# A transformer layer with routed experts: VectorE's order at a unit's start, gates and scatters one unit later, a shift moved to VectorE

## The chip, the cores and the metric

The kernel runs on one core of a Trainium2 chip. The metric is device time in microseconds (us), the median of several executions. The engines are TensorE (PE; its weight loads are listed as PEld), VectorE (DVE), ScalarE (ACT), GpSimd (POOL) and SyncE (SP). Each runs its own instructions in program order, and they meet at semaphores.

## The reference

One layer over x of 32 batches x 128 rows x 256 columns: cross attention with 16 heads of 16 columns, then a mixture of 8 experts of which each row takes 2.

```python
x = x + attention(layernorm(x), ctx, ctx, tau, delta, Wq, bq, Wk, bk, Wv, bv, Wo, bo)
    # scores = q.k * tau[b] + delta[b, s];  a = softmax(scores / sqrt(16));  out = (a @ v) @ Wo.T + bo
x = x + ffn(layernorm(x), router_w, w_gate, w_up, w_down)
    # logits = xt @ router_w.T;  g = sigmoid(top 2 logits), divided by their sum + 1e-10
    # out = sum over the two experts of g * ((silu(xt @ w_gate[e]) * (xt @ w_up[e])) @ w_down[e])
```

## The kernel before

**Two parts.** The first part, up to about 430 us, does attention, the second norm and the routing, and scatters every normed row twice into an HBM table, once for each of its experts (`routed_rows`). The second part goes over 72 tiles of 128 rows of that table, expert by expert, and at the end adds the two results of each row to x. The change is in the first part alone.

**Steps.** The first part is a pipeline written out by hand. Each engine has a function `step(it, loc)`, called for every step in order by `attention_blocks`; an iteration `it` has 32 steps (`loc` 0 to 31), the iterations 1 and 2 are a hardware loop, the others are written out. A batch takes 4 steps, a unit (two batches) 8, a group (four batches, the grain of routing and of an expert's weights) 16. The code writes j = loc % 4, s = loc % 8, w = loc % 16. A condition such as `if s == 0` places a piece of work at a step, and the order of the `if`s in `step` is the order of the engine's queue within it. `inside(...)` tells whether the batch, unit or group meant exists.

**VectorE (DVE), the order within a step.** At j = 2: the attention output is added to X1 (L823), then `bn_stats` (L826) and `bn_aggr` (L832) of the second norm into `mv2`. At s = 2: `tokens_low(1)` (L908), the low half of the turned context. At s = 0: `bn_stats` twice (L845) and `bn_aggr` twice (L849), the first norm's statistics of the unit after next. At even steps: the maximum of the scores (L856), which TensorE turns with L1344 and which the next scores wait for. At j = 0: the low half of the turned attention output (L865), which TensorE's projection L1261 waits for. At s = 0: `tokens_low(0)` (L908), the low half of the turned x, which must be out of the PSUM bank before TensorE turns the context into it (L1236). At j = 3: the softmax division into ON (L878, L882). Then the routing, by w: 9, 12, 13 and 14 copy the logits, take the top two and make masks; 15 makes the gates (L946 to L955); 1 makes the slots from ranks and counts (L960 to L970). At s = 3: the QB scaling (L897). fp32 numbers are split into a rounded high half and a low half, three matmuls standing for one exact one.

**GpSimd (POOL).** At j = 2: `rstd2` of the second norm in two operations (L706, L708), then `shift2` = -mean x rstd2 (L711). At w = 2 to 5: the scatters of the group before, two for each of its four batches (L723, `DMA_INDIRECT`). At j = 3: two copies into XP (L732, L733). At s = 0: rstd and shift of the first norm (L742 to L748). At s = 7: the bias added to two batches of X1 (L758). At w = 10 to 15: the low halves of six pieces of the expert weights (L763).

**ScalarE (ACT).** At j = 2, behind the exp (L1060) and the copy of OT (L1085), it makes XP = X1 x rstd2 + shift2 (L1094), which TensorE turns at the next step (L1332) for the logits (L1293). At w = 9 to 14 it makes the high halves of the six weight pieces (L1139). **SyncE (SP)** writes the split weights out at w = 0 and 1, once all six low halves are there, and loads the next raw ones at w = 2 to 4.

**The drain.** Iteration `NIT` is partial: `attention_blocks` ends it at step `SPI // 2 + 6` = 22. Its last scatters, those of group 7, and a table of tiles on DVE come before the second part.

Of the kernel before, what the change touches and what calls it, by code (L numbers as in the profile page):

```python
# [5 lines left out]
F32 = mybir.dt.float32  # L6
# [8 lines left out]
P = 128  # L15
# [3 lines left out]
G = 4  # L19
# [31 lines left out]

SPLIT = ((0, 0), (0, 1), (1, 0))
TABLE = 25


def expert_at(place):
# [9 lines left out]
def build(nc, x, ctx_in, tau, delta, Wq, bq, Wk, bk, Wv, bv, Wo, bo, router, w_gate, w_up, w_down, out):  # L66
# [8 lines left out]
    with ExitStack() as stack:  # L75
# [461 lines left out]
        def pass_waits(eng):  # L537


            eng.sem_inc(waits_met[eng], 1)  # L540
# [17 lines left out]
        def attention_blocks(eng, step):  # L558

            for it, first, end in ((-1, SPI // 2, SPI), (0, 0, SPI)):  # L560
                for loc in range(first, end):
                    step(it, loc)
            with eng.Fori(1, NIT - 1) as it:
                for loc in range(SPI):
                    step(it, loc)
            for it, first, end in ((NIT - 1, 0, SPI), (NIT, 0, SPI // 2 + 6)):
                for loc in range(first, end):
                    step(it, loc)

# [102 lines left out]
        def _(pool):  # L672
# [23 lines left out]
            def step(it, loc):  # L696
                ul, s, j, w = loc // 8, loc % 8, loc % G, loc % 16

                if j == 2:
                    bl = (loc - 10) // G  # L700
                    if inside(it, BPI, bl, NB):
                        pool.wait_ge(ln2_step, it * BPI * 3 + 3 * (bl + 1))
                        if inside(it, BPI, bl - 1, NB):
                            pool.wait_ge(xp_ready, it * BPI + bl)
                        pass_waits(pool)
                        pool.tensor_scalar(rstd2[:, :], mv2[:, 1:2], LN_EPS, None, ALU.add).then_inc(ln2_rstd, 1)  # L706
                        pool.wait_ge(ln2_rstd, it * BPI * 3 + 3 * bl + 1)
                        pool.tensor_tensor(rstd2[:, :], rstd2[:, :], minus_half[:, 0:1], ALU.pow).then_inc(ln2_rstd, 1)  # L708
                        pool.wait_ge(ln2_rstd, it * BPI * 3 + 3 * bl + 2)
                        pass_waits(pool)  # L710
                        pool.tensor_scalar(shift2[:, :], mv2[:, 0:1], rstd2[:, 0:1], -1.0, ALU.mult, ALU.mult  # L711
                                           ).then_inc(ln2_rstd, 1)

                if 2 <= w <= 5:
                    i = w - 2
                    gl = (loc - 34 - i) // 16
                    if inside(it, GPI, gl, NG):
                        bl = RB * gl + i
                        pool.wait_ge(route_step, it * GPI * NR + NR * (gl + 1))
                        pool.wait_ge(xp_copied, it * BPI * 2 + 2 * (bl + 1))  # L720
                        pass_waits(pool)
                        for k in range(2):
                            pool.indirect_dma_start(  # L723
                                routed[:, :], bass.IndirectOffsetOnAxis(ap=slot[:, gl % 2, i, k:k + 1].bitcast(U32), axis=0),
                                XP[:, bl % RING, k, :], None).then_inc(scattered[bl % RING], 16)
# [8 lines left out]
                                         out_rows[:, :].rearrange("p (k b) -> p k b", k=2)[:, :, bass.ds(it * BPI + bl, 1)]  # L734
                                         .rearrange("p k o -> p (k o)")).then_inc(xp_copied, 1)

                if s == 0 and inside(it, UPI, ul + 2, NU):
                    pool.wait_ge(ln1_stats, it * UPI * 4 + 4 * (ul + 3))
                    if inside(it, UPI, ul + 1, NU):
                        pool.wait_ge(xn_ready, it * UPI * UB + UB * (ul + 2))  # L740
# [16 lines left out]
                        xb = X1[:, bass.ds((it * (UPI * UB) + UB * (ul + 2) + b) * D, D)]  # L757
                        pool.tensor_tensor(xb, xb, bo_all[:, :], ALU.add).then_inc(x_biased, 1)  # L758

                if 10 <= w and inside(it, 2, loc // 16, NE):  # L760
                    i = w - 10
                    pool.wait_ge(high_ready, (it * 2 + loc // 16) * 6 + i + 1)
                    pool.tensor_tensor(split_chunk(1, i), w_raw[:, i * CHW:(i + 1) * CHW],  # L763
                                       split_chunk(0, i).bitcast(F32), ALU.subtract).then_inc(low_ready, 1)

# [4 lines left out]
        def _(dve):  # L770
# [34 lines left out]
            def step(it, loc):  # L805
# [28 lines left out]
                if s == 2:  # L834
                    tokens_low(it, ul, 1)

                if s == 0 and inside(it, UPI, ul + 2, NU):
                    dve.wait_ge(x_in[(ul + 2) % 4], it * 16 + 16 * ((ul + 2) // 4 + 1))
                    if inside(it, UPI, ul + 1, NU):
# [7 lines left out]
                    pass_waits(dve)  # L847
                    for b in range(UB):
                        dve.bn_aggr(ln_mv[:, b, :], ln_stats[:, b, :]).then_inc(ln1_stats, 1)  # L849

                if loc % 2 == 0:
                    m = loc // 2
                    if inside(it, PPI, m, NPH):
                        h = m % 2
                        dve.wait_ge(s1_done, 2 * (it * PPI + m + 1))
                        dve.tensor_reduce(NM[:, 2 * h:2 * h + 2, 0:G],  # L856
                                          PS[:, 0:2, :].rearrange("p r (g s) -> p r g s", g=G),
                                          AX.X, ALU.max, negate=True).then_inc(max_found, 1)

                if j == 0:  # L860
                    bl = (loc - 8) // G
                    if inside(it, BPI, bl, NB):
                        dve.wait_ge(ont_high, it * BPI + bl + 1)
                        high, low = (t[:, :, :].rearrange("p k l -> p (k l)") for t in ONT)
                        dve.tensor_tensor(low, bank(7)[:, 0:KC * P], high.bitcast(F32), ALU.subtract  # L865
                                          ).then_inc(ont_ready, 1)

                if s == 0:
                    tokens_low(it, ul, 0)

                if j == 3:
                    bl = (loc - 7) // G
# [36 lines left out]

            def routing(it, loc):  # L910
                w = loc % 16
                if w not in (9, 12, 13, 14, 15, 1):
                    return
                gl = (loc - (32 if w == 1 else 16) - w) // 16
                if not inside(it, GPI, gl, NG):
                    return
                r0 = it * GPI * NR + NR * gl
# [16 lines left out]
                if w == 14:  # L934
# [9 lines left out]
                if w == 15:  # L944
                    dve.wait_ge(gate_exp, it * GPI + gl + 1)
                    route(13, dve.tensor_scalar(gp[:, :, :], ge[:, :, :], 1.0, None, ALU.add))  # L946
                    dve.wait_ge(route_step, r0 + 13)
                    route(14, dve.reciprocal(gs[:, :, :], gp[:, :, :]))
                    dve.wait_ge(route_step, r0 + 14)
                    route(15, dve.scalar_tensor_tensor(out=gsum[:, :], in0=gs[:, :, 0], scalar=1e-10,  # L950
                                                       in1=gs[:, :, 1], op0=ALU.add, op1=ALU.add))
                    dve.wait_ge(route_step, r0 + 15)
                    route(16, dve.reciprocal(grec[:, :], gsum[:, :]))
                    dve.wait_ge(route_step, r0 + 16)
                    route(17, dve.tensor_tensor(XP[:, old[0]:old[0] + RB, :, D], gs[:, :, :],  # L955
                                                grec[:, :].unsqueeze(2).to_broadcast([P, RB, 2]), ALU.mult))
                if w == 1:
                    dve.wait_ge(rank_done, it * GPI + gl + 1)
                    dve.wait_ge(route_step, r0 + 17)
                    route(18, dve.tensor_tensor(rank[:, :, :], bank(6)[:, RK:RK + RB * NE].rearrange("p (b e) -> p b e", e=NE),  # L960
                                                counts[:, :].unsqueeze(1).to_broadcast([P, RB, NE]), ALU.add))
                    dve.wait_ge(route_step, r0 + 18)
                    route(19, dve.tensor_tensor(counts[:, :], bank(6)[:, CN:CN + NE], counts[:, :], ALU.add))
                    route(20, dve.tensor_tensor(rsel[:, :, :, :], M[:, :, :, :],
                                                rank[:, :, :].unsqueeze(2).to_broadcast([P, RB, 2, NE]), ALU.mult))
                    dve.wait_ge(route_step, r0 + 20)
                    route(21, dve.tensor_reduce(slot_f[:, :], rsel[:, :, :, :].rearrange("p b k e -> p (b k) e"),
                                                AX.X, ALU.add))
                    dve.wait_ge(route_step, r0 + 21)
                    route(22, dve.tensor_copy(slot[:, gl % 2, :, :].rearrange("p b k -> p (b k)"), slot_f[:, :]))  # L970

            attention_blocks(dve, step)

# [51 lines left out]
        def _(act):  # L1025
# [7 lines left out]
            def step(it, loc):  # L1033
# [96 lines left out]
                        act.wait_ge(route_step, it * GPI * NR + NR * gl + 5)  # L1130
                        act.activation(ge[:, :, :], mx[:, :, 0:2], ACT.Exp, scale=-1.0).then_inc(gate_exp, 1)

                if 9 <= w < 15 and inside(it, 2, loc // 16, NE):
                    i, n = w - 9, loc // 16
                    if i == 0:
                        act.wait_ge(raw_in, (it * 2 + n) * 48 + 48)
                        if inside(it, 2, n - 1, NE):
# [7 lines left out]
        def _(pe):  # L1145
# [119 lines left out]
            def step(it, loc):  # L1265
# [70 lines left out]
                if loc % 2 == 1:  # L1336
                    m = loc // 2
                    if inside(it, PPI, m, NPH):
                        pe.wait_ge(max_found, it * PPI + m + 1)
                        if w in (9, 1):  # L1340
                            gl = (loc - (16 if w == 9 else 32) - w) // 16
                            if inside(it, GPI, gl, NG):
                                pe.wait_ge(route_step, it * GPI * NR + NR * gl + (1 if w == 9 else 19))
# [33 lines left out]
```

## Time and profile before

| | us |
|---|---|
| median of 3 runs | 834.03 |
| lowest, highest | 831.6, 839.78 |
| the profiled execution | 839.11 |
| its span, first to last instruction | 837.4 |
| TensorE busy | 710.7 (85%) |
| VectorE busy | 429.9 (51%) |
| ScalarE busy | 334.0 (40%) |
| GpSimd busy | 308.3 (37%) |
| mean granted TensorE clock | 0.913 |

The granted clock is a share of TensorE's full 2.4 GHz; 0.50 is its other level, 1.2 GHz. In lines ordered by time, "[2.06 <-DVE W L865]" at a line's end says that the engine had been idle for 2.06 us before it and that the instruction of line 865 on DVE ended this.

### The profile page before, as it was taken

Reading aid. Unit: us, or ns where it says so; the run is one execution under the profiler, and the core shown is the slowest. Engines: PE = TensorE matmul, PEld = TensorE weight load, DVE = VectorE, ACT = ScalarE, POOL = GpSimd, SP = SyncE. Lnnn points to the kernel's source line nnn. Section 1 sums busy time; section 2 is a strip of 40 time slices with the busy share of each in tenths; the row PEclk is TensorE's granted clock in tenths of the full one; section 3 lists DMA queues with packets and bytes.
Section 4 is the critical chain, followed back from the end, with each engine's and each line's share of the span. In section 5 each row is a group of like instructions: output and inputs, shape, how many; then the busy total and the mean of one; then the engine's idle time right before and its main releaser. Section 6 shows DMA issues by size and latency. Waiting matters only on the chain.

```text
span 837.4 us, 21244 instructions
## 1 busy us (share of the span) xinstructions
PE 710.7 (85%) x6795; PEld 618.8 (74%) x6796; DVE 429.9 (51%) x975; ACT 334.0 (40%) x648; POOL 308.3 (37%) x531
## 2 busy tenths in 40 slices
PE   4799998997899999987229999999999999999900
PEld 3688877786787888876128888888888888888800
DVE  4366675766546666845324444444444444444444
ACT  2366666556455666645003322223222223222200
POOL 3134456565546656545531222222222222222200
PEclk9999999898878999987559999999999999999955
DMA  4224353442616243360167151515233511111089
GB/s 134 87 68 175 104 211 120 152 166 99 220 27 219 98 168 125 148 183 2 64 175 291 58 196 59 204 49 191 61 133 122 198 50 52 50 57 40 22 249 352
DMA packets 55690, 108.41 MB, mean 129 GB/s; under 512 B 6709, under 2 KB 43840, under 8 KB 52032
## 3 DMA queue, kind: packets, MB, share of 16 engines
q1 hardware_dynamic: 38144, 80.49, 27.6%
q0 software_dynamic: 6528, 16.86, 5.8%
q10 hardware_dynamic: 10944, 10.04, 4.6%
q8 instruction: 50, 0.82, 0.4%
q14 instruction: 24, 0.20, 0.1%
HBM read 62.18 MB, written 46.24 MB: 129 GB/s over the span
## 4 chain that ended last, share of the span: by engine, by line
PE 73%; issue 7%; DVE 6%; ACT 4%; POOL 4%; SPq 2%; DMA 2%; ACTq 1%; DVEq 0%; POOLq 0%
PE PS L501 24%; PE PS L527 12%; PE PS L1243 5%; PE PS L1183 4%; PE PS L516 4%; PE PS L1217 3%; PE PS L1189 3%; PE PS L1202 3%; POOL routed_rows L723 3%; PE PS L1261 3%; PE PS L1250 2%; PE PS L488 2%; SPq L347 2%; PE PS L1236 2%; PE PS L1286 1%
## 5 line engine op out<-in xcount | busy, mean ns | idle before, releaser
L501 PE MATMUL PS<-W,XST_high 128*128 x576 | 186.6, 405 | 0.0
L372 POOL DMA_INDIRECT expert_rows<-V,META x72 | 70.8, 983 | 278.8 <-DVE V L444 273.9
L429 DVE TENSOR_TENSOR w_raw<-PS,w_raw 128x512 f32<-128x512 f32 x72 | 49.8, 692 | 186.0 <-ACT w_raw L404 186.0
L501 PEld LDWEIGHTS PS<-W,XST_high 128*128 128x128 f32 x576 | 104.0, 190 | 19.2
L501 PE MATMUL PS<-W,XST_low 128*128 x288 | 113.7, 395 | 0.0
L527 PE MATMUL PS<-W,HST_high 128*128 x576 | 111.8, 292 | 0.8 <-DVE V L444 0.8
L404 ACT ACTIVATE w_raw<-PS 128x512 f32<-128x512 f32 x72 | 43.1, 599 | 172.4 <-PE PS L501 172.4
L1060 ACT ACTIVATE AT<-PS,delta_col 128x1024 f32<-128x1024 f32 x64 | 71.4, 1115 | 72.3 <-PE PS L1202 70.4
L856 DVE TENSOR_REDUCE NM<-PS 128x8 f32<-128x1024 f32 x64 | 78.0, 1219 | 29.6 <-PE PS L1195 28.8
L527 PEld LDWEIGHTS PS<-W,HST_high 128*128 128x128 f32 x576 | 88.3, 190 | 1.2 <-issue 1.0
L1183 PE MATMUL PS<-QB,Kt 32*128 32x256 f32 x512 | 79.4, 431 | 4.0 <-issue 4.0
L527 PE MATMUL PS<-W,HST_low 128*128 x288 | 81.2, 282 | 0.0
L1189 PE MATMUL PS<-Kt,QB 32*128 32x128 f32 x1024 | 81.1, 301 | 0.0
L723 POOL DMA_INDIRECT routed_rows<-XP,slot x64 | 63.3, 990 | 27.1 <-issue 19.3
L1189 PEld LDWEIGHTS PS<-Kt,QB 32*128 32x128 f32 x1024 | 68.2, 202 | 0.1
L763 POOL TENSOR_TENSOR W<-w_raw,W 128x512 fp32r<-128x512 f32 x48 | 61.4, 1280 | 15.1 <-ACT W L1139 15.0
L397 ACT ACTIVATE XST_high<-PS 128x256 fp32r<-128x256 f32 x72 | 27.7, 385 | 96.1 <-PE PS L488 95.0
L501 PEld LDWEIGHTS PS<-W,XST_low 128*128 128x128 f32 x288 | 54.6, 190 | 12.3
L1243 PE MATMUL PS<-W 128*128 128x256 f32 x384 | 59.1, 308 | 3.2 <-DVE QB L897 1.8
L1183 PEld LDWEIGHTS PS<-QB,Kt 32*128 32x128 f32 x512 | 47.6, 200 | 15.9 <-issue 14.7
L1243 PEld LDWEIGHTS PS<-W 128*128 128x128 f32 x384 | 52.6, 208 | 7.3 <-issue 3.1
L527 PEld LDWEIGHTS PS<-W,HST_low 128*128 128x128 f32 x288 | 54.4, 189 | 0.0
(165 smaller groups left out, 1319.0 us busy)
## 6 DMA issues: line engine op xcount, KB each, us to landing
split_weights<-W SPq DMA_DIRECT2D x14, 1536.0 KB
W<-split_weights SPq DMA_DIRECT2D x14, 1536.0 KB, 8.8
XP<-routed_rows ACTq DMA_DIRECT2D x72, 129.0 KB, 2.1
W<-expert_rows SPq DMA_DIRECT2D x16, 512.0 KB, 8.8
X<-in_x_dram SPq DMA_DIRECT2D x16, 256.0 KB, 3.4
CTX<-in_ctx_dram SPq DMA_DIRECT2D x16, 256.0 KB, 3.2
w_raw<-in_L_ffn_w_gate_dram SPq DMA_DIRECT2D x8, 512.0 KB
w_raw<-in_L_ffn_w_up_dram SPq DMA_DIRECT2D x8, 512.0 KB
```

Of the source, the lines that this page charges most:

```text
L372: pool.indirect_dma_start(expert_out[:, :], bass.IndirectOffsetOnAxis(ap=META[:, t % TPI, 1:2].bitcast(U32), axis=0), YS[:, t % TPI, :], N ...
L404: act.activation(SG[:, t % 2, :], bank(2 * (t % 2)), ACT.Silu).then_inc(silu_ready, 1)
L429: dve.tensor_tensor(HS[:, t % 2, :], bank(2 * (t % 2) + 1), SG[:, t % 2, :], ALU.mult).then_inc(h_ready, 1)
L501: ins = pe.matmul(bank(2 * (t % 2) + n), XST[a][:, t % 2, k * P:(k + 1) * P], W[:, bass.ds(w0 + (b * EW + (2 * k + n) * F), F)], start=(k ...
L527: ins = pe.matmul(bank(6)[:, 0:D], HST[a][:, t % 2, c * P:(c + 1) * P], W[:, bass.ds(w0 + (b * EW + GUW + c * D), D)], start=(c == 0 and i ...
L723: pool.indirect_dma_start(routed[:, :], bass.IndirectOffsetOnAxis(ap=slot[:, gl % 2, i, k:k + 1].bitcast(U32), axis=0), XP[:, bl % RING, k ...
L763: pool.tensor_tensor(split_chunk(1, i), w_raw[:, i * CHW:(i + 1) * CHW], split_chunk(0, i).bitcast(F32), ALU.subtract).then_inc(low_ready, 1)
L856: dve.tensor_reduce(NM[:, 2 * h:2 * h + 2, 0:G], PS[:, 0:2, :].rearrange("p r (g s) -> p r g s", g=G), AX.X, ALU.max, negate=True).then_in ...
L1060: act.activation(AT[:, (m - 1) % 2, :, :].rearrange("p r t -> p (r t)"), PS[:, 2:4, :].rearrange("p r t -> p (r t)"), ACT.Exp, scale=SCALE ...
L1183: pe.matmul(bank(2 + r)[:, 2 * c * P:2 * (c + 1) * P].rearrange("p (n l) -> p n l", n=2), Kt[group(m - 1, r), ou, c, ot], QB[group(m - 1, ...
L1189: pe.matmul(bank(r)[:, (2 * c + n) * P:(2 * c + n + 1) * P], QB[group(m, r), nu, c, n, nt], Kt[group(m, r), nu, c, nt], start=(c == 0 and ...
L1243: ins = pe.matmul(bank(5)[:, c * UT:(c + 1) * UT], wt[a][:, k, c * P:(c + 1) * P], src[b][:, k, :], start=(k == 0 and i == 0), stop=(k == ...
```

## The change

- DVE: at a step with s = 0 the order becomes maximum, low half of the attention output, `tokens_low(0)`, and only then the first norm's statistics. At j = 2 `shift2` is made on DVE, behind the maximum, once POOL has `rstd2`.
- DVE's routing: the gates go from w = 15 to w = 4 of the next group's steps, and so behind the slots of w = 1; the step numbers that others wait for change with them.
- POOL: no `shift2`; the scatters go from w = 2 to 5 to w = 6 to 9; the first norm's rstd from s = 0 to s = 1; the six low halves of the weights from w = 10 to 15 to w = 9, 11, 12, 13, 15 and 0.
- ACT: the six high halves from w = 9 to 14 to w = 8, 9, 11, 12, 13 and 15.
- The drain has four more steps, to 26, for the later scatters.

In the diff the hunks of POOL come first, then DVE's `shift2` and its routing, then ACT. Cut from it: on DVE the maximum, the low half and `tokens_low(0)`, taken away unchanged from behind the statistics and put ahead of them, and the routing operations moved between w = 15, 1 and 4.

```diff
+HIGH_AT = (8, 9, 11, 12, 13, 15)
+LOW_AT = (9, 11, 12, 13, 15, 0)
...
-            for it, first, end in ((NIT - 1, 0, SPI), (NIT, 0, SPI // 2 + 6)):
+            for it, first, end in ((NIT - 1, 0, SPI), (NIT, 0, SPI // 2 + 10)):
...
-                        pool.wait_ge(ln2_rstd, it * BPI * 3 + 3 * bl + 2)
-                        pass_waits(pool)
-                        pool.tensor_scalar(shift2[:, :], mv2[:, 0:1], rstd2[:, 0:1], -1.0, ALU.mult, ALU.mult
-                                           ).then_inc(ln2_rstd, 1)
-
-                if 2 <= w <= 5:
-                    i = w - 2
-                    gl = (loc - 34 - i) // 16
+
+                if 6 <= w <= 9:
+                    i = w - 6
+                    gl = (loc - 38 - i) // 16
...
-                if s == 0 and inside(it, UPI, ul + 2, NU):
+                if s == 1 and inside(it, UPI, ul + 2, NU):
                     pool.wait_ge(ln1_stats, it * UPI * 4 + 4 * (ul + 3))
...
-                if 10 <= w and inside(it, 2, loc // 16, NE):
-                    i = w - 10
-                    pool.wait_ge(high_ready, (it * 2 + loc // 16) * 6 + i + 1)
+                n = loc // 16 - (w == 0)
+                if w in LOW_AT and inside(it, 2, n, NE):
+                    i = LOW_AT.index(w)
+                    pool.wait_ge(high_ready, (it * 2 + n) * 6 + i + 1)
...
+                if j == 2:
+                    bl = (loc - 10) // G
+                    if inside(it, BPI, bl, NB):
+                        dve.wait_ge(ln2_rstd, it * BPI * 3 + 3 * bl + 2)
+                        pass_waits(dve)
+                        dve.scalar_tensor_tensor(out=shift2[:, :], in0=mv2[:, 0:1], scalar=-1.0, in1=rstd2[:, :],
+                                                 op0=ALU.mult, op1=ALU.mult).then_inc(ln2_rstd, 1)
...
-                if w not in (9, 12, 13, 14, 15, 1):
+                if w not in (9, 12, 13, 14, 1, 4):
                     return
-                gl = (loc - (32 if w == 1 else 16) - w) // 16
+                gl = (loc - (32 if w < 9 else 16) - w) // 16
...
-                if 9 <= w < 15 and inside(it, 2, loc // 16, NE):
-                    i, n = w - 9, loc // 16
+                if w in HIGH_AT and inside(it, 2, loc // 16, NE):
+                    i, n = HIGH_AT.index(w), loc // 16
```

## Rows read from the trace of the kernel before

**Rows 1.** The page, span in 40 equal slices: granted TensorE clock in tenths.
```profile
PEclk9999999898878999987559999999999999999955
```

**Rows 2.** Windows, one per 16 steps: length, engines busy (instructions), PEclk, DMA share, GB/s.
```profile
112.61:157.83 45.22, 40.95 (x579) 35.60 (x579) 29.70 (x79) 27.77 (x54) 27.23 (x47) 0.96 0.43 153
...
303.24:347.35 44.11, 40.69 (x579) 35.60 (x578) 30.90 (x79) 27.57 (x54) 27.42 (x47) 0.96 0.39 139
347.35:391.04 43.69, 36.98 (x517) 31.80 (x517) 25.58 (x66) 24.06 (x46) 21.68 (x35) 0.89 0.51 159
66.56:106.57 40.01, 38.80 (x575) 33.89 (x570) 26.59 (x65) 27.54 (x53) 19.44 (x38) 1.00 0.41 146
sum 318.44, PE 289.94 PEld 253.07 DVE 202.55 ACT 189.99 POOL 177.89; mean PE 41.42 PEld 36.15 DVE 28.94 ACT 27.14 POOL 25.41
```

**Rows 3.** Waits of TensorE, 100 to 415 us: total us, times, longest us.
```profile
PE PS L1332 <- ACT XP L1094: 16.1, 6, 8.6
PE PS L1261 <- DVE W L865: 11.0, 11, 2.1
PE PS L1183 <- issue: 4.0, 1, 4.0
```

**Rows 4.** Timeline around two steps with w = 0: start, length, instruction.
```profile
157.17 1.00 DVE L955 TENSOR_TENSOR XP<-gs,grec 128x8 f32<-128x8 f32 x1
158.08 0.74 DVE L845 BATCH_NORM_STATS2 ln_stats<-X 128x6 f32 x2
...
160.72 1.65 PE L1261 MATMUL PS<-W 128*128 128x256 f32 x6 [2.06 <-DVE W L865]
...
349.00 0.98 PE L1261 MATMUL PS<-W 128*128 128x256 f32 x6 [0.82 <-DVE W L865]
```

**Rows 5.** Windows of low clock behind seven waits: shortest, longest, sum of seven.
```profile
115.25:118.60 3.35, 3.35 (x21) 3.02 (x25) 2.51 (x10) 0.75 (x2) 0.50 (x2) 0.51 1.05 444
...
230.37:241.60 11.23, 11.02 (x108) 9.71 (x108) 4.13 (x8) 4.44 (x9) 5.21 (x12) 0.55 0.10 25
...
sum 53.15, PE 52.41 PEld 46.47 DVE 24.40 ACT 19.14 POOL 17.36; mean PE 7.49 PEld 6.64 DVE 3.49 ACT 2.73 POOL 2.48
```

**Rows 6.** Timeline of POOL, w = 2 to w = 8 of one group.
```profile
120.90 1.23 POOL L723 DMA_INDIRECT routed_rows<-XP,slot  x1 [0.84 <-issue]
...
130.43 0.96 POOL L723 DMA_INDIRECT routed_rows<-XP,slot  x1 [0.30 <-issue]
131.47 0.24 POOL L706 TENSOR_SCALAR rstd<-mv 128x1 f32<-128x1 f32 x1
...
134.31 1.41 POOL L758 TENSOR_TENSOR X<-X,bo_all 128x256 f32 x2
135.81 0.23 POOL L742 TENSOR_SCALAR ln_rstd<-ln_mv 128x2 f32<-128x2 f32 x1
...
137.06 0.50 POOL L748 TENSOR_SCALAR ln_shift<-ln_mv,ln_rstd 128x1 f32<-128x1 f32 x2 [0.21 <-POOL ln_rstd L744]
```

**Rows 7.** Timeline of TensorE in the same stretch.
```profile
133.71 0.44 PE L1332 MATMUL PS<-ident,XP 128*128 128x128 f32 x2 [1.39 <-ACT XP L1094]
```

**Rows 8.** Lines of POOL, 112 to 391 us: busy us, mean ns, idle before.
```profile
L763 POOL TENSOR_TENSOR W<-w_raw,W 128x512 fp32r<-128x512 f32 x37 | 47.3, 1278 | 11.1 <-ACT W L1139 11.0
```

**Rows 9.** Window of 8 us around a step with w = 8.
```profile
176.00:184.00 8.00, 7.69 (x130) 6.65 (x130) 5.37 (x12) 5.24 (x10) 4.93 (x12) 1.00 0.09 29
```

**Rows 10.** Timeline in the quiet stretch, w = 6 and w = 11.
```profile
85.90 0.18 DVE L832 BATCH_NORM_AGGREGATE mv<-st 128x2 f32<-128x6 f32 x1 [0.17 <-DVE st L826]
...
99.00 0.38 PE L1332 MATMUL PS<-ident,XP 128*128 128x128 f32 x2
```

**Rows 11.** Timeline of DVE and POOL in the drain.
```profile
401.83 0.18 DVE L832 BATCH_NORM_AGGREGATE mv<-st 128x2 f32<-128x6 f32 x1 [0.19 <-DVE st L826]
...
407.07 0.24 POOL L706 TENSOR_SCALAR rstd<-mv 128x1 f32<-128x1 f32 x1
...
426.05 0.96 POOL L723 DMA_INDIRECT routed_rows<-XP,slot  x1 [0.30 <-issue]
```

More of the change, by code:

```diff
@@ L835, in step @@
                     tokens_low(it, ul, 1)
+                if loc % 2 == 0:
+                    m = loc // 2
+                    if inside(it, PPI, m, NPH):
+                        h = m % 2
+                        dve.wait_ge(s1_done, 2 * (it * PPI + m + 1))
+                        dve.tensor_reduce(NM[:, 2 * h:2 * h + 2, 0:G],
+                                          PS[:, 0:2, :].rearrange("p r (g s) -> p r g s", g=G),
+                                          AX.X, ALU.max, negate=True).then_inc(max_found, 1)
+                if j == 2:
[5 more added lines that the diff above has]
+                                                 op0=ALU.mult, op1=ALU.mult).then_inc(ln2_rstd, 1)
+                if j == 0:
+                    bl = (loc - 8) // G
+                    if inside(it, BPI, bl, NB):
+                        dve.wait_ge(ont_high, it * BPI + bl + 1)
+                        high, low = (t[:, :, :].rearrange("p k l -> p (k l)") for t in ONT)
+                        dve.tensor_tensor(low, bank(7)[:, 0:KC * P], high.bitcast(F32), ALU.subtract
+                                          ).then_inc(ont_ready, 1)
+                if s == 0:
+                    tokens_low(it, ul, 0)
                 if s == 0 and inside(it, UPI, ul + 2, NU):
@@ L849, in step @@
                         dve.bn_aggr(ln_mv[:, b, :], ln_stats[:, b, :]).then_inc(ln1_stats, 1)
[L851 to L869, printed above, removed]
                 if j == 3:
@@ L943, in routing @@
                     route(12, dve.tensor_tensor(Mb[:, :, :], M[:, :, 0, :], M[:, :, 1, :], ALU.add))
[L944 to L956, printed above, removed]
@@ L957, in routing @@
                 if w == 1:
                     dve.wait_ge(rank_done, it * GPI + gl + 1)
-                    dve.wait_ge(route_step, r0 + 17)
-                    route(18, dve.tensor_tensor(rank[:, :, :], bank(6)[:, RK:RK + RB * NE].rearrange("p (b e) -> p b e", e=NE),
+                    dve.wait_ge(route_step, r0 + 12)
+                    route(13, dve.tensor_tensor(rank[:, :, :], bank(6)[:, RK:RK + RB * NE].rearrange("p (b e) -> p b e", e=NE),
                                                 counts[:, :].unsqueeze(1).to_broadcast([P, RB, NE]), ALU.add))
+                    dve.wait_ge(route_step, r0 + 13)
@@ new lines, in routing @@
+                    route(14, dve.tensor_tensor(counts[:, :], bank(6)[:, CN:CN + NE], counts[:, :], ALU.add))
+                    route(15, dve.tensor_tensor(rsel[:, :, :, :], M[:, :, :, :],
+                                                rank[:, :, :].unsqueeze(2).to_broadcast([P, RB, 2, NE]), ALU.mult))
+                    dve.wait_ge(route_step, r0 + 15)
+                    route(16, dve.tensor_reduce(slot_f[:, :], rsel[:, :, :, :].rearrange("p b k e -> p (b k) e"),
+                                                AX.X, ALU.add))
@@ L962, in routing @@
+                    dve.wait_ge(route_step, r0 + 16)
+                    route(17, dve.tensor_copy(slot[:, gl % 2, :, :].rearrange("p b k -> p (b k)"), slot_f[:, :]))
+                if w == 4:
+                    dve.wait_ge(gate_exp, it * GPI + gl + 1)
+                    route(18, dve.tensor_scalar(gp[:, :, :], ge[:, :, :], 1.0, None, ALU.add))
                     dve.wait_ge(route_step, r0 + 18)
-                    route(19, dve.tensor_tensor(counts[:, :], bank(6)[:, CN:CN + NE], counts[:, :], ALU.add))
@@ L964, in routing @@
-                    route(20, dve.tensor_tensor(rsel[:, :, :, :], M[:, :, :, :],
-                                                rank[:, :, :].unsqueeze(2).to_broadcast([P, RB, 2, NE]), ALU.mult))
+                    route(19, dve.reciprocal(gs[:, :, :], gp[:, :, :]))
+                    dve.wait_ge(route_step, r0 + 19)
+                    route(20, dve.scalar_tensor_tensor(out=gsum[:, :], in0=gs[:, :, 0], scalar=1e-10,
+                                                       in1=gs[:, :, 1], op0=ALU.add, op1=ALU.add))
@@ L966, in routing @@
                     dve.wait_ge(route_step, r0 + 20)
-                    route(21, dve.tensor_reduce(slot_f[:, :], rsel[:, :, :, :].rearrange("p b k e -> p (b k) e"),
-                                                AX.X, ALU.add))
+                    route(21, dve.reciprocal(grec[:, :], gsum[:, :]))
                     dve.wait_ge(route_step, r0 + 21)
-                    route(22, dve.tensor_copy(slot[:, gl % 2, :, :].rearrange("p b k -> p (b k)"), slot_f[:, :]))
+                    route(22, dve.tensor_tensor(XP[:, old[0]:old[0] + RB, :, D], gs[:, :, :],
+                                                grec[:, :].unsqueeze(2).to_broadcast([P, RB, 2]), ALU.mult))
@@ L1342, in step @@
                             if inside(it, GPI, gl, NG):
-                                pe.wait_ge(route_step, it * GPI * NR + NR * gl + (1 if w == 9 else 19))
+                                pe.wait_ge(route_step, it * GPI * NR + NR * gl + (1 if w == 9 else 14))
                         pe.transpose(bank(6)[:, 0:P], NM[:, :, :].rearrange("p r i -> p (r i)"), ident[:, :]
```

## The prediction

> **What bounds the kernel now.** I read the strip of clock digits first, then the windows cut at every sixteenth step, then who waits for whom on TensorE, and last the lines in order of time around each wait. The digits show full speed with single dips between 100 and 400 us [rows 1]. One stretch of 16 steps with no scatter in it runs 40.0 us, TensorE busy for 38.8 of it at a granted clock of 1.00. The six stretches from 112.6 to 391.0 us, each with one group's scatters, take 278.4 us by the sum row less the quiet stretch; the first took 45.2, the last, which has no next unit to prepare, 43.7 [rows 2]. So TensorE's own program sets the attention part, and what can be won or lost there is waits of TensorE and the low clock behind them.
>
> The waits have two causes [rows 3]. (a) The projection L1261 waits for DVE's low half of the attention output: 11.0 us. Five of these stand at w = 0, four of about 2 us each and the last 0.82, 8.7 us together; rows 4 have the second and the last. The lines in order of time show the queue ahead: the gates' last operation until 158.17, the first norm's statistics from 158.08, then the maximum, and only then the low half, with TensorE idle 2.06 us [rows 4]. (b) The transpose L1332 waits for XP: 16.1 us, less 8.6 and 0.9 in the final drain, so 6.5 us in the body. There POOL issues eight scatters from 120.90 to 131.39, and rstd2 of w = 6 starts only at 131.47 [rows 6]. A third wait, 4.0 us at the loop's back edge, isn't touched.
>
> Behind each of the seven waits of 1.8 us or more (four of kind a, two of kind b, and the loop's) the clock stood at its 1.2 GHz level for a while: from 3.35 to 11.23 us long, 53.15 us in all, the clock averaging 0.54 over them, where the waits of 0.8 and 1.4 us left it at 2.4 GHz [rows 5, 7]. Length times what was missing from 1.00 gives 24.3 us lost, 3.5 us per stretch; the loop's share is 4.5, the six others 19.8.
>
> Do waits and lost clock add up? Five stretches of rows 2 take 318.44 - 40.01 - 43.69 = 234.7 us; at 40.5 each (40.0 and half a microsecond for rank matmuls) they are 32.2 over. Their waits and lost clock sum to 37.0. So of what I add up 0.87 reaches the time, and I scale both sides by that.
>
> **What the change removes.** At w = 0 the maximum, the low half and the token low half go ahead of the statistics (two bn_stats of 0.74 us together and their aggregates, some 1.1 us) and the gates (five operations, 2.5 us, one of them 1.00 us) leave w = 15. The last of the five units shows what the statistics alone were worth: it has none, and the wait is 0.82 rather than 2.0 [rows 4]. But the statistics then stand between the first token low half and the second, which the projection of w = 3 needs; there I expect part of the microsecond back. I leave 0.9 us per unit: gain 8.7 - 5 x 0.9 = 4.2 us (between 0 and 8.7). Wait (b) at w = 7 goes with the scatters that caused it: 6.5 us (5 to 6.5). All six low stretches go with them, 19.8 us (15 to 20). Sum 30.5, scaled 26.5 us.
>
> The gates at w = 4, about 1.0 us where POOL runs nothing, lie in DVE's idle time before the add of w = 6; without that cover they would cost 1.0 us per group. shift2 on DVE stands behind the maximum: statistics, a token low half of 0.7, a maximum of 1.2 and a tiny operation of 0.2 still end before ScalarE has finished exp and OT, so I cost it at nothing (bounds 0 and 2 us overall). SP's split writes start one POOL piece, 1.28 us [rows 8], later, and ScalarE asks for the new raw weights one step earlier; the transfers of that group are over by then (DMA share 0.09 from 176 us, while the step w = 8 begins near 182 [rows 9]), so nothing (bounds 0 and 6).
>
> **What it adds: POOL between rstd2 of w = 6 and rstd2 of w = 10.** Before, that interval held the shift, copies, bias and the first norm's rstd. After, POOL's program has there, in order: rstd pair 0.9; scatters with the copies between them, 130.43 + 0.96 - 120.90 = 10.5, and 0.4 to 0.8 before the first; bias 1.41; first norm's rstd and shift, 135.81 to 137.56, 1.75; split piece 1.28, its first place being w = 9; gaps 0.4. That is 16.7 to 17.1 us after mv of w = 6 is there [rows 6, 8]. From rstd2's start until TensorE can start L1332 took 133.71 - 131.47 = 2.2 us [rows 6, 7]. So XP can be had 19.0 us after mv of w = 6. In the quiet stretch TensorE reached that transpose 99.00 - 85.90 = 13.1 us after it [rows 10]. Stall: 5.9 us per group. The sixth group has neither bias nor first norm in it but fewer matmuls too: 5.2 us. Six stalls: 34.7 us, and they are longer than all waits of before but one, so each should pull the clock down: 6 x 3.5 = 21 us (between 6 x 1.6 and 6 x 5, the shortest and longest stretch seen). Sum 55.7, scaled 48.5 us.
>
> Who is queued behind? DVE now waits in its own queue for that rstd2 (to make shift2), so ON and QB come late too; they need 2.4 us after it, and TensorE has L1332, L1344 and the scores, some 3 us, in between, so I add nothing (bound: 2 us per group). ScalarE waits for shift2 ahead of XN and the next NMT, as it did.
>
> What hangs on a page alone: the Trainium skill, DMA: Bandwidth & Descriptors, "Latency and other measured facts", puts the emission by GpSimd's cores at about 1 us a transfer, where the pitch seen here is 1.26 us (120.90 to 130.43 in seven intervals with the copies in one). By the page's figure the stall would be an estimated 1.9 us shorter and the sum 10 us lower, near 843.
>
> **The drain.** rstd2 of the last batch has its input at 402.01 and starts at 407.07, behind group 6's scatters; the last scatter starts at 426.05 [rows 11]. After the change rstd2 comes first, and POOL then issues all 16 scatters in one row: 403.1 + 16 x 1.26 + 0.6 = 423.9 rather than 427.0. Gain 3.1 us (0 to 5). The gates now follow the slots instead of running beside rank's matmuls, about 0.6 us, hidden under those scatters.
>
> **Sum.** 48.5 - 26.5 - 3.1 = +19 us. The profiled execution took 839.1 (span 837.4 and 1.7 around it), which is 5.1 over the median of three, within their spread of 831.6 to 839.8. 839.1 + 19 = 858; against the median, 834.0 + 19 = 853.
>
> **Rivals.**
> - The late rstd2 carries further. DVE's wait keeps ON, QB and the next maximum back, and the stall is 8 us with 5 us of lost clock: 6 x 13 x 0.87 - 26.5 - 3.1 = +38, 872 us. For it: one more engine is held. Against: the 3 us of TensorE work in between.
> - The reorder at w = 0 doesn't do what it says, as the wait moves to the token low halves at w = 2 and 3: only (b) and its clock are won. +13 more, 866 us. Against: 0.82 without statistics.
> - The stalls come but the clock isn't pulled down by them: 34.7 x 0.87 - 29.6 = +1, 835 us. Against: seven of seven.
> - The other side: POOL's heap isn't late enough to matter, since its work between the two rstd2 is 12.4 us or less instead of 16.9, for example scatters at 0.7 us. The stalls stay at 1.4 us, which left the clock alone: 6 x 1.4 x 0.87 - 29.6 = -22, 812 us. It decides from some 12 us on; for it speaks only that the issue gap of 0.30 isn't explained by any row.
>
> **How the numbers follow.** Likeliest case 0.56 (its own range 840 to 868); carries further 0.14; reorder without effect 0.08; clock untouched 0.10; other side 0.12. About 1%, 8 us, is what a measurement of this kernel tells from no change. Slower by more: 0.78; within: 0.10; faster: 0.12. The range for 8 in 10 goes from 832, which leaves out the other side, to 878.
>
> **What would show it.** Right: in the lines of POOL, rstd2 L706 of w = 10 starts some 7 us after its mv; TensorE's waits for XP at w = 11 of some 6 us, six times; waits for L865 at w = 0 under 1 us; clock digits dipping a third into each stretch, not at its start. Wrong: rstd2 of w = 10 within 3 us of mv, or L1332 without a wait there, and stretches of 41 to 42 us.

## The result and the profile after

The changed kernel takes 869.4 us (median of four, 867.2 to 869.5) against 834.1 us: a ratio of 1.040, interval 1.035 to 1.045. The forecast was 853 us, slower, with a range of 832 to 878: the sign and the range held, the size fell short, +19 us forecast and +35 us measured. The two profiled executions are 839.1 and 869.4 us, 30.3 apart; the rows below are of that pair.

The granted clock now dips a third into each stretch instead of at its start, and each dip is deeper than in [rows 1]:
```profile
PEclk9799998896798969798556999999999999999965
```

Windows of the changed kernel, the quiet stretch first and then one per 16 steps (columns as in [rows 2]):
```profile
66.51:107.65 41.14, 39.01 (x575) 33.71 (x570) 27.00 (x70) 27.88 (x53) 18.37 (x34) 1.00 0.40 142
113.69:165.63 51.94, 43.94 (x578) 38.08 (x578) 29.19 (x83) 28.22 (x54) 26.34 (x42) 0.87 0.38 134
...
326.36:377.33 50.97, 43.75 (x578) 37.95 (x578) 28.85 (x83) 28.23 (x54) 26.33 (x44) 0.87 0.33 120
377.33:425.48 48.15, 41.29 (x517) 35.12 (x516) 23.16 (x69) 24.29 (x46) 21.77 (x32) 0.78 0.45 144
sum 352.93, PE 302.54 PEld 261.76 DVE 195.40 ACT 192.90 POOL 171.87; mean PE 43.22 PEld 37.39 DVE 27.91 ACT 27.56 POOL 24.55
```
The six stretches with scatters take 352.93 - 41.14 = 311.8 us, and took 278.4: +33.4. The quiet stretch has grown too, from 40.01 to 41.14, and with it what lies in front of the six stretches, by 1.1 us. The drain, from the last one's end to the first tile of the second part, is 37.7 us and was 41.1: -3.4. The second part is 0.8 shorter. The sum is +30.3.

Who TensorE waited for between 100 and 450 us (columns as in [rows 3]; L1341 is the old L1332, L1270 the old L1261):
```profile
PE PS L1341 <- ACT XP L1103: 34.7, 9, 5.5
PE PS L1192 <- issue: 4.1, 1, 4.1
PE PS L1270 <- DVE W L860: 2.8, 8, 0.8
...
PE PS L1353 <- DVE lg L932: 2.4, 5, 0.6
PE PS L1353 <- DVE counts L959: 2.3, 4, 0.7
```
The waits for the low half, 11.0 us, are down to 2.8. Those for XP stand at another step, w = 11, and are 5.45, 5.23, 5.20, 5.23, 4.87 and 3.29 us in the body. Small new ones have come at L1353 (the old L1344), which turns the maxima.

The timeline of POOL over the same steps as [rows 6], and its last scatters in the drain:
```profile
129.51 0.22 POOL L710 TENSOR_SCALAR rstd<-mv 128x1 f32<-128x1 f32 x1 [6.73 <-DVE mv L833]
129.82 0.57 POOL L712 TENSOR_TENSOR rstd<-rstd,minus_half 128x1 f32<-128x1 f32 x1
130.91 1.24 POOL L723 DMA_INDIRECT routed_rows<-XP,slot  x1 [0.52 <-issue]
...
136.45 1.40 POOL L758 TENSOR_TENSOR X<-X,bo_all 128x256 f32 x2
...
141.87 0.96 POOL L723 DMA_INDIRECT routed_rows<-XP,slot  x1 [0.30 <-issue]
142.85 0.27 POOL L742 TENSOR_SCALAR ln_rstd<-ln_mv 128x2 f32<-128x2 f32 x1
...
144.61 1.27 POOL L764 TENSOR_TENSOR W<-w_raw,W 128x512 fp32r<-128x512 f32 x1
145.96 0.23 POOL L710 TENSOR_SCALAR rstd<-mv 128x1 f32<-128x1 f32 x1
...
437.96 1.11 POOL L723 DMA_INDIRECT routed_rows<-XP,slot  x1 [0.21 <-issue]
...
457.48 0.96 POOL L723 DMA_INDIRECT routed_rows<-XP,slot  x1 [0.30 <-issue]
```
POOL is never idle for more than 0.52 us between the two rstd2, at 129.51 and 145.96. This is its heap: 16.45 us of queued work, and the second rstd2 starts 16.7 us after the mv of w = 6. The input of the second was there at about 139.4. And what happened on the other engines when it came, in the whole timeline:
```profile
146.99 0.16 DVE L852 SCALAR_TENSOR_TENSOR shift<-mv,rstd 128x1 f32<-128x1 f32 x1 [5.86 <-POOL rstd L712]
...
147.37 0.60 ACT L1103 ACTIVATE XP<-X,shift,rstd 128x256 f32 x1 [5.58 <-DVE shift L852]
...
148.02 0.69 PE L1341 MATMUL PS<-ident,XP 128*128 128x128 f32 x2 [5.45 <-ACT XP L1103]
```

Windows of low clock behind five of those waits (columns as in [rows 5]):
```profile
148.02:159.50 11.48, 11.48 (x106) 10.30 (x108) 4.88 (x21) 5.86 (x13) 4.31 (x5) 0.52 0.01 2
...
359.85:370.60 10.75, 10.75 (x88) 9.57 (x92) 4.59 (x20) 5.85 (x13) 4.25 (x5) 0.50 0.01 2
sum 53.69, PE 53.68 PEld 47.81 DVE 22.31 ACT 29.07 POOL 21.32; mean PE 10.74 PEld 9.56 DVE 4.46 ACT 5.81 POOL 4.26
```
Length times what is missing from 1.00 makes 5.2 to 5.5 us lost each time, 5.3 in the mean; at the 1.2 GHz level that is a stretch of 10.3 to 11.0 us. Behind the sixth wait, 3.29 us long, the level stays low through the last steps until the stretch ends, so its share can't be told from that of the drain:
```profile
406.18:425.48 19.30, 18.21 (x162) 15.11 (x162) 6.14 (x25) 8.90 (x17) 8.00 (x11) 0.50 0.00 1
```

### The profile page after: what moved, and what is told of

Its sections match the earlier page's. It is cut to its first block, busy times and chain, and to the rows that moved or that the text cites. A ratio compares the mean times of both kernels' runs of the same rounds, so it can differ in the third digit from the quotient of the medians.

```text
span 867.6 us, 21226 instructions
## 1 busy us (share of the span) xinstructions
PE 722.1 (83%) x6795; PEld 626.4 (72%) x6796; DVE 422.2 (49%) x1007; ACT 337.4 (39%) x648; POOL 299.2 (34%) x499
## 4 chain that ended last, share of the span: by engine, by line
PE 69%; POOL 9%; issue 8%; DVE 5%; ACT 2%; SPq 2%; DMA 2%; ACTq 0%; DVEq 0%; POOLq 0%
PE PS L505 23%; PE PS L531 12%; PE PS L1252 5%; POOL routed_rows L723 4%; PE PS L1192 4%; PE PS L520 4%; PE PS L1226 3%; PE PS L1198 2%; PE PS L1259 2%; PE PS L1270 2%; PE PS L492 2%; SPq L351 2%; PE PS L1211 2%; PE PS L1302 1%; PE PS L1341 1%
## 5 line engine op out<-in xcount | busy, mean ns | idle before, releaser
L1192 PE MATMUL PS<-QB,Kt 32*128 32x256 f32 x512 | 82.8, 446 | 4.1 <-issue 4.1
L1198 PE MATMUL PS<-Kt,QB 32*128 32x128 f32 x1024 | 83.4, 306 | 0.0
L1198 PEld LDWEIGHTS PS<-Kt,QB 32*128 32x128 f32 x1024 | 70.3, 207 | 0.1
L1252 PE MATMUL PS<-W 128*128 128x256 f32 x384 | 62.7, 321 | 4.5 <-DVE W L917 2.6
L1252 PEld LDWEIGHTS PS<-W 128*128 128x128 f32 x384 | 56.1, 221 | 8.5 <-DVE W L917 4.8
L1192 PEld LDWEIGHTS PS<-QB,Kt 32*128 32x128 f32 x512 | 49.5, 208 | 16.6 <-issue 13.3
```

The costliest lines, as they stand in the source:

```text
L1192: pe.matmul(bank(2 + r)[:, 2 * c * P:2 * (c + 1) * P].rearrange("p (n l) -> p n l", n=2), Kt[group(m - 1, r), ou, c, ot], QB[group(m - 1, ...
L1198: pe.matmul(bank(r)[:, (2 * c + n) * P:(2 * c + n + 1) * P], QB[group(m, r), nu, c, n, nt], Kt[group(m, r), nu, c, nt], start=(c == 0 and ...
L1252: ins = pe.matmul(bank(5)[:, c * UT:(c + 1) * UT], wt[a][:, k, c * P:(c + 1) * P], src[b][:, k, :], start=(k == 0 and i == 0), stop=(k == ...
```

## The experiments

Three theories on the slowdown went in. Theory 1: what POOL has to do between rstd2 of w = 6 and of w = 10 sets the wait. Theory 2: the shift moved to DVE holds that engine up. Theory 3: the moved weight pieces, or the transfers behind them. e1 to e4 ran on one chip, e5 to e8 on a second and e9 on a third, each group with the kernel before beside it. Each ratio is to that neighbour, so kernels of different groups are compared by their ratios.

**e1: the scatters alone, four steps later, in the kernel before.**
```diff
-                if 2 <= w <= 5:
-                    i = w - 2
-                    gl = (loc - 34 - i) // 16
+                if 6 <= w <= 9:
+                    i = w - 6
+                    gl = (loc - 38 - i) // 16
```


> The kernel before with one edit: POOL's scatters at w = 6 to 9 instead of 2 to 5 (and the drain four steps longer). shift2 stays on POOL, DVE's order and the weight pieces stay. Theory 1 (POOL's heap): between rstd2 of w = 6 and rstd2 of w = 10 POOL then has 0.9 + 0.5 (shift) + 11.0 (scatters, copies, first gap) + 1.4 (bias) + 1.75 (first norm) + 0.3 = 15.8 us, 0.9 less than in the changed kernel, so TensorE waits for XP at w = 11 some 4.3 us six times (it was 5.2), the waits for XP at w = 7 are gone, and those for the low half at w = 0 stay at about 2 us: slower than before by 3.5 to 6%, near 863 to 883 us. Theory 2 (the shift moved to DVE is what costs, by holding DVE in its own queue): no shift on DVE here, so no long wait, 825 to 840 us. Theory 3 (the moved weight pieces and the transfers behind them): untouched here, so also about 830 us.

Measured: 867.2 us, ratio 1.037 (1.031 to 1.042). POOL's heap and TensorE's waits from 112 to 418 us:
```profile
129.95 0.22 POOL L706 TENSOR_SCALAR rstd<-mv 128x1 f32<-128x1 f32 x1 [6.75 <-DVE mv L832]
...
146.14 0.24 POOL L706 TENSOR_SCALAR rstd<-mv 128x1 f32<-128x1 f32 x1
```
```profile
PE PS L1332 <- ACT XP L1094: 29.6, 6, 5.6
PE PS L1261 <- DVE W L865: 11.4, 12, 2.1
```
Theories 2 and 3 fall as causes: with the shift on POOL and the pieces where they were, this one edit gives nearly the whole slowdown. The waits are 29.6 us in six, 4.9 each, not 4.3; the heap was 16.2 us, not 15.8.

The low clock behind them was shorter than in the changed kernel. Of the windows behind the first five waits, 5.0 to 5.6 us long, the shortest, the longest and the sum:
```profile
254.41:258.75 4.34, 4.34 (x53) 3.73 (x53) 0.92 (x1) 3.12 (x7) 3.32 (x5) 0.50 0.01 4
...
357.46:368.00 10.54, 10.54 (x88) 9.37 (x92) 3.13 (x16) 6.37 (x14) 4.63 (x6) 0.51 0.01 2
sum 37.49, PE 37.48 PEld 33.12 DVE 10.42 ACT 22.68 POOL 20.47; mean PE 7.50 PEld 6.62 DVE 2.08 ACT 4.54 POOL 4.09
```
About half of 37.49 is lost, 3.7 us each, where waits of the same length cost 5.3 in the changed kernel. No run here shows why. e1 keeps the waits at w = 0 and their low clock instead, and comes out at nearly the same time.

**e2: the order on DVE alone, in the kernel before.** The block of the first norm's statistics moves behind `tokens_low(0)`, nothing else.

> The kernel before with one edit: on DVE at s = 0 the first norm's statistics stand behind tokens_low(0) instead of ahead of the maximum. Gates stay at w = 15, scatters at w = 2 to 5, shift2 on POOL. Theory 1: the four waits of 2 us for L865 at w = 0 fall to about 0.8 us (what the last unit, which has no statistics, showed), the clock stays up behind them, the waits for XP at w = 7 stay: 834 minus 4 x 1.2 minus 11 us of lost clock, plus up to 1 us a group for the later statistics: 818 to 826 us. Rival (the wait moves on to the token low halves at w = 2 and 3, and nothing is won): 830 to 838 us.

Measured: 845.7 us, ratio 1.009 (1.005 to 1.014): slightly slower, not faster. TensorE's waits from 112 to 396 us:
```profile
PE PS L1332 <- ACT XP L1094: 14.8, 6, 2.9
PE PS L1261 <- DVE W L851: 6.4, 10, 1.0
```
The waits at w = 0 did what was said of them, from 2 us to 1. But those for XP at w = 7 went from 6.5 to 14.8 us. The slots come no earlier, since the statistics now stand ahead of them: from TensorE's transpose of XN at w = 0 (L1236) to the first scatter it is 8.1 us before (112.81 to 120.90) and 8.0 here (115.27 to 123.23). The scatters then take their 10.5 us whatever TensorE does; a TensorE that gets to w = 7 sooner waits longer. TensorE also waits 0.7 us for the counts there (L1344), as in the changed kernel. Neither side of the expectation named that; the rival had the right result at the wrong place.

**e3: the changed kernel, scatters spread over the steps.**
```diff
-LOW_AT = (9, 11, 12, 13, 15, 0)
+LOW_AT = (10, 11, 12, 13, 15, 0)
+SCATTER_AT = {5: ((0, 0), (0, 1)), 6: ((1, 0),), 7: ((1, 1),), 8: ((2, 0),), 10: ((2, 1),), 12: ((3, 0),), 13: ((3, 1),)}
...
-                if 6 <= w <= 9:
-                    i = w - 6
-                    gl = (loc - 38 - i) // 16
+                for i, k in SCATTER_AT.get(w, ()):
+                    gl = (loc - 32 - w) // 16
```


> The changed kernel with the eight scatters of a group spread over the steps: two at w = 5, one each at w = 6, 7, 8, 10, 12 and 13, and the first low half of the weights at w = 10 instead of 9. Theory 1: between rstd2 of w = 6 and of w = 10 POOL has 0.9 + 3 x 1.27 + 0.6 + 1.4 + 1.75 = 8.5 us, less than the 9 us until the next mv is there, so the waits of 5 us for XP and the half clock behind them vanish. Per group 5.2 + 4.8 us less: 869 - 60 = 809, give or take 8; faster than before. Theory 2 (DVE held by its own wait for rstd2, whatever POOL's load): waits shrink too, so this run alone doesn't tell it from theory 1. Theory 3 (weight pieces, transfers): five of six pieces stand as in the changed kernel, so 860 us or more.

Measured: 817.6 us, ratio 0.978 (0.972 to 0.984): by the two ratios 52 us below the changed kernel, for the same work in other places of one queue. (The drain is four steps longer for the later scatters.) POOL's timeline:
```profile
127.04 0.27 POOL L711 TENSOR_SCALAR rstd<-mv 128x1 f32<-128x1 f32 x1
...
135.58 0.22 POOL L741 TENSOR_SCALAR ln_rstd<-ln_mv 128x2 f32<-128x2 f32 x1 [1.92 <-DVE ln_mv L877]
...
137.41 0.23 POOL L711 TENSOR_SCALAR rstd<-mv 128x1 f32<-128x1 f32 x1
```
POOL now idles before the first norm's rstd; it is no longer late. The waits for XP are down to 0.3 to 0.9 us, 5.1 in all between 100 and 370 us. From 60 to 366 us the clock is below full only around the wait at the loop's back edge (195.5 to 206).

**e4: the changed kernel, shift2 back on POOL.** DVE's `scalar_tensor_tensor` goes, POOL's `tensor_scalar` of the kernel before comes back.

> The changed kernel with shift2 back on POOL, all else as changed. Theory 1: POOL is as late at w = 10, plus 0.3 us for the shift; DVE is free but TensorE waits for XP all the same: waits of 5.2 to 5.7 us at w = 11 stay, 866 to 873 us. Theory 2 (DVE held): the waits fall by several us, below 850 us.

Measured: 871.9 us, ratio 1.041 (1.036 to 1.046), as the changed kernel. TensorE's waits from 112 to 428 us:
```profile
PE PS L1337 <- ACT XP L1099: 34.6, 6, 6.4
```
The waits grew by about 0.9 us each, more than the 0.5 expected at most, with the heap at 17.2 us. Holding DVE isn't the cause. Moving the shift off POOL made the waits shorter, but the two times aren't told apart.

**e5: the scatters spread in the kernel before, one edit.**
```diff
+SCATTER_AT = {2: ((0, 0), (0, 1)), 3: ((1, 0),), 4: ((1, 1),), 5: ((2, 0),), 6: ((2, 1),), 8: ((3, 0),), 10: ((3, 1),)}
```


> The kernel before with one edit: a group's eight scatters spread over the steps (two at w = 2, one each at w = 3, 4, 5, 6, 8 and 10). DVE's order, gates, shift and weight pieces stay. Theory 1: the waits for XP at w = 7 (1.4, 2.1, 0.7, 2.3 us) and the half clock behind two of them go; the waits at w = 0 (four of 2 us) and the half clock behind them stay. 6.5 + 8 us less per execution, and 5 us less in the drain, scaled down for what the waits take over from each other: ratio 0.975 to 0.99. Rival (the earlier arrival of TensorE makes another wait of the same size): 0.995 to 1.005.

Measured: 818.4 us, ratio 0.981 (0.974 to 0.988). The waits for XP are gone from the body but for one of 0.3 us, and those of 2 us at w = 0 are all there. What their clock did was new. Windows behind the first, second and fourth:
```profile
112.18:116.00 3.82, 3.82 (x63) 3.33 (x64) 3.27 (x11) 0.98 (x3) 1.05 (x4) 1.00 1.04 431
154.57:160.00 5.43, 5.43 (x63) 4.83 (x64) 3.86 (x11) 1.04 (x3) 1.90 (x6) 0.69 1.08 414
...
290.62:300.00 9.38, 9.38 (x90) 8.35 (x94) 4.68 (x14) 4.11 (x9) 5.33 (x11) 0.64 0.98 345
```
A wait of 1.8 us stayed without consequence, and behind the three of 2 us the clock was low for 3.4, 3.4 and 6.8 us. In e2 it wasn't low behind a wait of 2.56 us either:
```profile
184.38:195.38 11.00, 10.07 (x143) 8.43 (x143) 6.16 (x14) 6.96 (x14) 5.80 (x13) 1.00 0.17 45
```
That the clock falls behind each wait of 1.8 us or more held for the seven waits of the kernel before and isn't a rule.

**e6: the same spread, and e2's order on DVE.**

> The same spread of the scatters in the kernel before, and on DVE the statistics of s = 0 behind tokens_low(0). Gates stay at w = 15, shift2 on POOL, weight pieces as before. The order alone made the waits at w = 0 fall from 2 to 1 us and those at w = 7 rise to 2.5. Theory 1: with the scatters out of the way both are gone and no stretch of half clock is left but the loop's: ratio 0.96 to 0.975, at least as fast as the changed kernel with spread scatters (0.978). Rival (the gates at w = 15 must move too, else DVE is late at w = 0 and the clock falls there): 0.98 to 0.99.

Measured: 815.6 us, ratio 0.976 (0.972 to 0.980). That is the lowest ratio of all, and not told apart from e3, e5 or e9. The order, worth nothing alone, makes 0.5% behind the spread by the medians, which the intervals don't separate from nothing; gates, shift and pieces can stay where they were without loss. One short dip of the clock was left besides the loop's, behind a wait of 0.92 us (window 293.07 to 297.00, clock 0.57), so "no stretch" was not quite met.

**e7: e3, with the statistics behind the routing.** On DVE they go to s = 1 behind `routing`, on POOL the first norm's rstd to s = 2 behind rstd2.

> The changed kernel with the spread scatters, and the first norm's statistics moved once more: on DVE to s = 1 behind the routing, on POOL its rstd to s = 2 behind rstd2. Theory: the small waits of L1344 for the counts (0.7) and the logits' copy (0.5) came from the statistics standing ahead of the routing, some 1.1 us per group, so 6 to 8 us less than without this step: ratio 0.965 to 0.972. Rival (they only move on to the next item): 0.975 to 0.98.

Measured: 838.0 us, ratio 1.004 (0.999 to 1.008), 20 us worse than e3. Both sides were wrong. ScalarE's timeline at one w = 11:
```profile
145.88 0.60 ACT L1102 ACTIVATE XP<-X,shift,rstd 128x256 f32 x1
148.35 1.09 ACT L1112 ACTIVATE XN<-X,ln_shift,ln_rstd 128x256 f32 x2 [1.87 <-POOL ln_shift L747]
149.35 0.61 ACT L1147 ACTIVATE W<-w_raw 128x512 fp32r<-128x512 f32 x1
149.98 0.27 ACT L1050 ACTIVATE W<-PS 64x128 fp32r<-64x128 f32 x1
```
XN waits for the later rstd, and behind XN and a weight piece in ScalarE's queue stands the copy L1050 that TensorE's scores need: four waits of 1.9 us and one of 1.7 there, and five of 1.1 to 1.6 us at w = 3 for a token low half. The small waits of L1352, 0.5 us and 0.7, are gone, traded for these larger ones.

**e8: the changed kernel, 3.1 us off the heap.** First norm's rstd behind rstd2 (s = 2), first low half at w = 10; all eight scatters stay.

> The changed kernel with 3.1 us taken off POOL's heap between rstd2 of w = 6 and of w = 10: the first norm's rstd (1.75 us) goes behind rstd2 at s = 2, and the first low half of the weights (1.3 us) to w = 10. All eight scatters stay at w = 6 to 9. Theory 1: the heap is 13.3 us instead of 16.5, and the waits at w = 11 fall one for one, from 5.2 to about 2.1 us, six times. The clock still falls behind each, as it did behind all of 1.8 us or more: ratio 1.04 - 6 x 3.1 / 834 = 1.015 to 1.025. If the low clock's length follows the wait's length as well, 1.00 to 1.01. Rival (the heap isn't what sets the wait): 1.03 to 1.045.

Measured: 849.2 us, ratio 1.019 (1.013 to 1.025), in the range expected. The profiled execution is the longest of the four, 856.6 us. TensorE's waits from 105 to 380 us, five of the six:
```profile
PE PS L1341 <- ACT XP L1103: 10.8, 5, 2.4
...
PE PS L1211 <- ACT W L1051: 3.9, 5, 0.8
```
The heap is 13.36 us from rstd2 to rstd2, 3.1 less, and the mean wait of those five 2.15 instead of 5.20, 3.1 less: one for one. That makes theory 1 a measured one. Not so the sixth, 3.03 us after 3.29: that group gives up only the low half, 1.2 us of heap (379.52 to 391.03), and here the low half runs beside the shift on DVE, which took 1.10 us where it takes 0.16 in the other places:
```profile
391.92 1.25 POOL L764 TENSOR_TENSOR W<-w_raw,W 128x512 fp32r<-128x512 f32 x1
392.09 1.10 DVE L852 SCALAR_TENSOR_TENSOR shift<-mv,rstd 128x1 f32<-128x1 f32 x1 [2.44 <-POOL rstd L712]
```
The low clock of the five: the window behind the first, and the sum.
```profile
149.78:159.50 9.72, 8.88 (x77) 7.86 (x78) 3.96 (x18) 5.08 (x11) 5.94 (x8) 0.65 0.01 3
...
sum 44.61, PE 40.67 PEld 35.35 DVE 19.84 ACT 22.46 POOL 29.71; mean PE 8.13 PEld 7.07 DVE 3.97 ACT 4.49 POOL 5.94
```
The lost clock is 3.4 us behind each (9.72 x 0.35), where it was 5.3. So the time was met with a sum of other terms than expected: five waits shorter and not six, less lost clock, and new waits of 0.8 us at L1211, whose copy now stands behind a later XN as in e7.

**e9: e3 with the shift on POOL and another spread.** One scatter each at w = 5, 6, 7, 8, 10, 11, 12 and 15.

> The changed kernel with shift2 back on POOL and the scatters spread so that none but one stands ahead of rstd2 of w = 6 (one each at w = 5, 6, 7, 8, 10, 11, 12 and 15), the first low half of the weights at w = 10. POOL's work between rstd2 of w = 6 and of w = 10 is 0.9 + 0.5 + 3 x 1.27 + 0.6 + 1.4 + 1.75 = 8.9 us. Theory: in the changed kernel with the other spread there were still 5.1 us of waits for XP, and they came from two scatters ahead of that rstd2 and from shift2 behind the maximum; both are gone: 3 to 5 us less than its 0.978, ratio 0.972 to 0.975. Rival (the small waits move on, or the last scatter at w = 15 makes the slot late): 0.976 to 0.982.

Measured: 819.5 us, ratio 0.977 (0.972 to 0.982). The waits for XP didn't fall: 6.2 us in six (112 to 385 us), where e3's 5.1 were expected to vanish. The ratio lies in the rival's range; this step bought nothing.

## Why the prediction was right in sign and short in size

- **POOL's heap, right.** Forecast 16.7 to 17.1 us behind mv, measured 16.7. XP was forecast 19.0 us after the mv of w = 6 and could be used after 18.7 (129.28 to 148.02). Waits of 5.9 us were forecast and 5.2 came, as TensorE reached that transpose later than in the quiet stretch of before. Heap and mean of the first five waits go together: 13.4 and 2.15 us in e8, 16.2 and 5.3 in e1, 16.45 and 5.2 in the changed kernel, 17.2 and 6.1 in e4. The sixth wait was priced at 5.2 us and is 3.3: its heap is only 12.7 us long (391.44 to 404.17).
- **The lost clock, the step that failed.** "3.5 us per stretch", the mean behind waits of 1.8 to 4.0 us, was carried over to waits of 5. Those measured cost 5.3 each, so the five come to 26.6 us and not 17.5; the sixth can't be told from the drain. Scaled by 0.87 that is 8 of the 11 us between +19 and the profiled +30.3. The bound of 5 per stretch was the better value here, though e1's waits of the same length cost 3.7; e8's of 2.2 us cost 3.4, as the prediction had it for such waits. The 5 us by which the medians' difference (35) exceeds that of the two profiled executions aren't placed by any row.
- **The order at w = 0.** Forecast gain 4.2 us of waits; the waits for the low half fell by 8.2. But the statistics now stand ahead of the counts and of the logits' copy, and L1353 waits 5.5 us for these, where nothing was counted. The quiet stretch is 1.1 us longer; that this comes from the same order and from shift2 behind the maximum is likely and not shown. Over the body it would be some 7 us, and the shorter waits (29.3 us in all, 34.7 forecast) nearly cancel it.
- **What removing (a) and (b) is worth** was priced too high. e3 has both removed and no heap, and gains 2.2%, 18 us, e6 2.4%, 20 us, where the prediction has 26.5 and 3.1 for the drain. Some of the rest went into small waits (in e3 5.1 us for XP and 5.5 at L1352). The other side of the sum, 48.5 us for the stalls, stands against the 52 us between e3 and the changed kernel. And the prediction added (a) and (b) as if each stood by itself, while e2 shows that (a) alone is paid back at (b).
- **Adding up.** The five full stretches of after take 263.6 us; less 41.64 each (the quiet stretch and half a microsecond, as in the prediction) they are 55.4 over, and their waits (26.0 and 4.1) and lost clock (26.6 and 4.4 for the loop) sum to 61.1: 0.91, where 0.87 was used.
- **The drain.** Forecast -3.1 us, measured -3.4, with 16 scatters in one row from 437.96 to 458.44.
- **The rivals.** "Carries further" expected 872 us by ON and QB coming late. The time came out near it, but not that way: DVE made ON and QB from 147.12 to 149.40, TensorE waited for neither, and the stall was 5.2 us and not 8. Its 5 us of lost clock, however, was the right size. "The reorder doesn't do what it says" had the result that e2 measures for the reorder alone, but the wait moved to XP at w = 7, not to the token low halves. The clock as untouched and the heap as harmless are refuted by the rows above.
- **A page's figure.** The scatters of the drain keep a pitch of 13.92 / 11 = 1.27 us (443.56 to 457.48): 0.96 us for the instruction and 0.30 before the next. The Trainium skill (DMA: Bandwidth & Descriptors, "Latency and other measured facts") gives about 1 us to the first byte of a DMA from GpSimd, as the time its cores take to emit it. The 0.96 us agrees with this figure, and the pitch, by which a heap is counted, is longer than it. A heap by the page's figure would be an estimated 2 us shorter, and the waits, by e8's one for one, an estimated 3 us; the measured pitch decides.

## What to carry to other kernels

Work taken off one step of an in-order queue lands on another, so count the whole queue between two deadlines, not the step that is relieved. Here eight issues at 1.27 us each did no harm spread out (0.981 as the only edit, e5) and cost 3.7% as a block moved in front of a short operation that TensorE waits for (e1). When an engine gets faster ahead of a resource with its own fixed pace, as in e2, look for the gain at the next meeting point before counting it. A wait of TensorE can cost more than its length, and what follows it isn't a constant: behind waits of some 5 us it was 3.7 us in the mean in e1 and 5.3 in the changed kernel. Give that term a range from waits of its own size, and don't carry over the mean of shorter ones.

## What the runs showed of the hardware

Behind waits of 4.9 to 5.5 us TensorE ran 10.3 to 11.0 us at 1.2 GHz in the changed kernel, and behind such of 5.0 to 5.6 us in e1 4.3 to 10.5. Behind those of 1.8 to 2.3 us in the kernel before it was anything from 3.4 to 10.1 us (the longest window, 11.23 us at a mean of 0.55), and behind one of 1.8 us in e5 and one of 2.56 in e2 nothing.

The gates got cheaper by moving. Lines of DVE before (112 to 391 us) and after (112 to 428 us), and the last of the seven before:
```profile
L955 DVE TENSOR_TENSOR XP<-gs,grec 128x8 f32<-128x8 f32 x7 | 6.2, 879 | 0.2
389.45 0.17 DVE L955 TENSOR_TENSOR XP<-gs,grec 128x8 f32<-128x8 f32 x1
```
```profile
L978 DVE TENSOR_TENSOR XP<-gs,grec 128x8 f32<-128x8 f32 x6 | 1.0, 174 | 0.2
```
At w = 15 six of the seven began beside POOL's low half of a weight piece, took 0.98 to 1.00 us and ended 0.02 to 0.04 us behind it. The seventh, at the same step, began after the last low half had ended at 388.74 and took 0.17, as all do at w = 4, where POOL is idle. The Trainium skill, SBUF — State Buffer, "SBUF: two separate sides", says that VectorE with two SBUF inputs and a GpSimd operation reading SBUF exclude each other for a whole instruction; the six and the seventh agree, and so does the shift in e8 (392.09), which ended at 393.19 beside a low half that ended at 393.17. The gates' first operation (L946), which has one tensor as its input, is slowed there too: 1.13 us beside a low half (387.64), 0.16 alone (413.65).
